# Routing and scattering of tokens moved from a stage of its own into the attention loop of a gated cross-attention and mixture-of-experts block

### Which function is being tuned?

```
# x: 64 batches of 128 tokens of width 128; ctx: 77 context rows of width 64 per batch; 16 heads of 8
x = x + tanh(g_xattn) * attention(layernorm(x), ctx, ctx)       # softmax(q k / sqrt(8)) v, then Wo, bo
xn = layernorm(x)
gate = softmax(xn @ Wg + bg)                                    # 8 experts
topk_scores, topk_idx = top_k(gate, 2)
topk_scores = topk_scores / (sum(topk_scores) + 1e-08)
for e in range(8):                                              # W1: 128 x 512, W2: 512 x 128
    y = gelu(xn @ W1[e] + b1[e]) @ W2[e] + b2[e]
    output += y * combine_w[..., e]                             # zero for experts that were not picked
x = x + tanh(g_ffn) * output
```

### What does the change do?

Routing is done for a group of eight batches inside the loop. With the last logits of a group at hand, VectorE does its 26 routing steps (on 8 x 8 values per partition) in the steps of the loop with index 5, 6, 7, 0 and 1 modulo 8, ScalarE its exponential at index 5, and PE its counts, now nine small matmuls into a free part of a scores bank, at index 1. A running `base` per expert takes the place of the prefix sums over all batches: each expert owns a region of 8448 rows in `routed`, so that a row's place is known without the totals. ScalarE writes the normalized rows of a batch into its buffer with a lag of 17 steps, VectorE their labels, and GpSimd scatters them in the loop with a lag of 18 steps. The loop has 82 steps past batch 0 in place of 69, three turns of eight are unrolled ahead of it instead of one, and the clearing DMAs go; instead SyncE fills 256 rows behind each expert's last row. A tile's first row is read from a table by a register load.

```diff
+    REGION = B * T + TILE
+    ROUTE = 26
...
-        routed = nc.dram_tensor("routed", (TILES * TILE, D + 1), F32, kind="Internal").ap()
+        routed = nc.dram_tensor("routed", (E * REGION + 2 * TILE, D + 1), F32, kind="Internal").ap()
...
-        logits = sb("logits", [T, B, E])
-        probs = sb("probs", [T, B, E])
+        logits = sb("logits", [T, XB, E])
+        shifted = sb("shifted", [T, XB, E])
...
+        top_now = sb("top_now", [T, XB, 2])
+        top = sb("top", [T, B, 2])
+        onehot = sb("onehot", [T, XB, 2, E])
+        chosen = sb("chosen", [T, XB + 1, E], BF16)
...
-        place = sb("place", [T, B, E])
-        slot_f = sb("slot_f", [T, B, 2])
-        slots = sb("slots", [T, B, 2], I32)
+        base = sb("base", [T, E])
...
+        labels = sb("labels", [T, XB, 2, 2], I32)
+        scale_now = sb("scale_now", [T, XB])
+        shift_now = sb("shift_now", [T, XB])
+        nrow = sb("nrow", [T, ROWS_DEEP, 2, D + 2])
...
+        count_ps = s_ps[:, 2, CH * LK + 8:CH * LK + 8 + (XB + 1) * E]
...
         FIRST = -CB
-        LAST_STEP = B + 5
-        ALL_CONSTS = 12
-        TURNS = (B - XB) // XB - 1
+        LAST_STEP = B + 18
+        ALL_CONSTS = 15
+        START = 3
+        TURNS = B // XB - 1 - START
         KM_IN = 16 * HEADS
-        CLEAR = TILES // 2 // TURNS
         def steps(eng, step):
-            for k in range(FIRST, XB):
+            for k in range(FIRST, START * XB):
                 step(k, k % XB, k // XB)
             with eng.Fori(0, TURNS) as i:
                 for u in range(XB):
-                    step(i * XB + (XB + u), u, i + 1)
+                    step(i * XB + (START * XB + u), u, i + START)
             for k in range(B - XB, LAST_STEP):
...
+        def group(u, turn):
+            return turn - 1 if u >= 5 else turn - 2
+        def has_group(k, u):
+            return (u >= 5 or u <= 1) and (not isinstance(k, int) or 0 <= group(u, k // XB) < B // XB)
+        def row_of(u, turn, lag):
+            j = (u - lag) % XB
+            g = turn - 2 if u >= lag - 2 * XB else turn - 3
+            return g, j, j % ROWS_DEEP, g * (XB // ROWS_DEEP) + j // ROWS_DEEP
...
+            sp.wait_ge(const_made, ALL_CONSTS)
+            for u in range(2):
+                sp.dma_start(routed[E * REGION + u * TILE:E * REGION + (u + 1) * TILE, :].rearrange(
+                    "(p s) d -> p s d", s=SUB), empty[:, u]).then_inc(filled, 16)
+            sp.wait_ge(fill_known, 1)
+            for e in range(E):
+                row = sp.value_load(fill_row[0:1, e:e + 1], min_val=0, max_val=E * REGION - TILE)
+                sp.dma_start(routed[bass.ds(row, TILE), :].rearrange("(p s) d -> p s d", s=SUB),
+                             empty[:, e % 2]).then_inc(filled, 16)
+            sp.wait_ge(filled, 16 * (E + 2))
+            sp.wait_ge(table_done, 1)
             for u in range(ROWS_DEEP):
                 sp.wait_ge(scattered[u], 32 * (B // ROWS_DEEP))
             def load_tile(i, u):
+                row = sp.value_load(tile_row[0:1, i:i + 1] if isinstance(i, int) else tile_row[0:1, bass.ds(i, 1)],
+                                    min_val=0, max_val=E * REGION + TILE)
                 if not isinstance(i, int):
                     sp.wait_ge(xgT_ps, i - 1)
                     sp.wait_ge(row_first_done, i - 1)
-                sp.dma_start(xg[:, u], routed[bass.ds(i * TILE, TILE), :].rearrange("(p s) d -> p s d", s=SUB)).then_inc(xg_in[u], 16)
+                sp.dma_start(xg[:, u], routed[bass.ds(row, TILE), :].rearrange("(p s) d -> p s d", s=SUB)).then_inc(xg_in[u], 16)
...
-                if isinstance(k, int):
-                    routing_consts(k)
-            steps(pool, step)
-            pool.wait_ge(cleared, 16 * 2 * TURNS)
-            with pool.Fori(0, B // ROWS_DEEP) as i:
-                for u in range(ROWS_DEEP):
-                    b = i * ROWS_DEEP + u
-                    pool.wait_ge(row_done, b * 3 + 3)
+                if has(k, 18):
+                    b = k - 18
+                    _, _, d, _ = row_of(u, turn, 18)
+                    pool.wait_ge(row_x, b + 1)
+                    pool.wait_ge(row_label, b + 1)
                     nc.gpsimd.sem_inc(pool_passed)
                     for c in range(2):
                         nc.gpsimd.indirect_dma_start(
-                            out=routed, out_offset=bass.IndirectOffsetOnAxis(ap=slot_now[:, u, c:c + 1], axis=0),
-                            in_=nrow[:, u, c, :], in_offset=None).then_inc(scattered[u], 16)
+                            out=routed, out_offset=bass.IndirectOffsetOnAxis(
+                                ap=nrow[:, d, c, D + 1:D + 2].bitcast(I32), axis=0),
+                            in_=nrow[:, d, c, 0:D + 1], in_offset=None).then_inc(scattered[d], 16)
...
-                if isinstance(k, int):
-                    if k == -1:
-                        scale_projection()
-                    if k == 6:
-                        act.wait_ge(const_made, ALL_CONSTS)
-                elif u in (2, 6):
-                    v = u // 4
-                    act.dma_start(routed.rearrange("(i u p s) d -> u p i (s d)", u=2, p=128, s=SUB)[
-                                      v, :, bass.ds(turn * CLEAR - CLEAR, CLEAR), :],
-                                  empty[:, v].rearrange("p s d -> p (s d)").unsqueeze(1).broadcast_to(
-                                      [128, CLEAR, SUB * (D + 1)])).then_inc(cleared, 16)
+                if has_group(k, u) and u == 5:
+                    g = group(u, turn)
+                    act.wait_ge(route, g * ROUTE + 2)
+                    nc.scalar.activation(probs[:, :, :], shifted[:, :, :], ACT.Exp).then_inc(gate_exp, 1)
+                if has(k, 17):
+                    g, j, d, uses = row_of(u, turn, 17)
+                    act.wait_ge(route, g * ROUTE + ROUTE)
+                    at(act, scattered[d], uses * 32)
+                    nc.scalar.activation(nrow[:, d, :, 0:D], xs[:, k - 17, :].unsqueeze(1).broadcast_to([T, 2, D]),
+                                         ACT.Identity, bias=shift_now[:, j:j + 1],
+                                         scale=scale_now[:, j:j + 1]).then_inc(row_x, 1)
+                if isinstance(k, int) and k == -1:
+                    scale_projection()
...
+                def routing(g):
+                    first = g * ROUTE
+                    if u == 5:
+                        if isinstance(g, int) and g == 0:
+                            dve.wait_ge(const_made, ALL_CONSTS)
+                        dve.wait_ge(logit_done, g * XB + XB)
+                        at(dve, route, first)
+                        nc.vector.tensor_reduce(group_stat[:, :], logits[:, :, :], AX.X, ALU.max).then_inc(route, 1)
+                        dve.wait_ge(route, first + 1)
+                        nc.vector.tensor_tensor(shifted[:, :, :], logits[:, :, :], over_experts(group_stat[:, :]),
+                                                ALU.subtract).then_inc(route, 1)
+                    if u == 6:
+                        dve.wait_ge(gate_exp, g + 1)
+                        nc.vector.tensor_reduce(group_stat[:, :], probs[:, :, :], AX.X, ALU.add).then_inc(route, 1)
+                        dve.wait_ge(route, first + 3)
+                        nc.vector.reciprocal(group_stat[:, :], group_stat[:, :]).then_inc(route, 1)
+                        dve.wait_ge(route, first + 4)
+                        nc.vector.tensor_tensor(probs[:, :, :], probs[:, :, :], over_experts(group_stat[:, :]),
+                                                ALU.mult).then_inc(route, 1)
+                        dve.wait_ge(route, first + 5)
+                        nc.vector.tensor_reduce(top_now[:, :, 0], probs[:, :, :], AX.X, ALU.max).then_inc(route, 1)
+                        dve.wait_ge(route, first + 6)
+                        nc.vector.tensor_tensor(onehot[:, :, 0, :], probs[:, :, :], over_experts(top_now[:, :, 0]),
+                                                ALU.is_equal).then_inc(route, 1)
+                        dve.wait_ge(route, first + 7)
+                        nc.vector.tensor_tensor(onehot[:, :, 0, :], onehot[:, :, 0, :], ranks, ALU.mult).then_inc(route, 1)
+                    if u == 7:
...
+                        nc.vector.tensor_tensor(onehot[:, :, 1, :], onehot[:, :, 1, :], over_experts(group_stat[:, :]),
+                                                ALU.is_equal).then_inc(route, 1)
+                        dve.wait_ge(route, first + 16)
+                        at(dve, count_done, g)
+                        nc.vector.tensor_tensor(chosen[:, 0:XB, :], onehot[:, :, 0, :], onehot[:, :, 1, :],
+                                                ALU.add).then_inc(route, 1)
+                        nc.vector.tensor_copy(top[:, bass.ds(g * XB, XB), :], top_now[:, :, :]).then_inc(route, 1)
+                    if u == 1:
+                        dve.wait_ge(route, first + 20)
```

(192 more changed lines are left out.)

21 lines of the change are left out of this document (4 added, 17 removed).

### Where does the old version spend its time?

One profiled execution on the slowest core, in us unless ns is written; L12 is line 12 of the kernel. 1 busy time (PEld: TensorE's weight loads), 2 busy tenths in 40 slices (PEclk: granted clock), 3 DMA queues, 4 the chain that ended last, 5 costly groups with the idle time before them and its releaser, 6 DMA issues.

```text
span 921.7 us, 22172 instructions
## 1 busy us (share of the span) xinstructions
PE 650.5 (71%) x6162; PEld 562.5 (61%) x6162; DVE 558.8 (61%) x1876; ACT 400.8 (43%) x997; POOL 425.0 (46%) x559
## 2 busy tenths in 40 slices
PE   3899999999999999992000000009999999999900
PEld 2677777777777777771000000009999999999900
DVE  5477776776767766766622222245666666766568
ACT  1466666666666666662000000005555555555400
POOL 1233333334333333331277777763555555556510
PEclk9999999999999999996555555558999999999955
DMA  3212212121515251200011111112222222222279
GB/s 77 45 19 53 61 32 72 50 73 50 164 50 164 52 139 49 39 2 0 17 52 52 53 54 52 52 49 56 72 79 78 74 78 77 77 72 80 63 250 306
DMA packets 90020, 67.52 MB, mean 73 GB/s; under 512 B 34946, under 2 KB 83588, under 8 KB 89988
## 3 DMA queue, kind: packets, MB, share of 16 engines
q1 hardware_dynamic: 62112, 35.25, 15.4%
q0 software_dynamic: 8704, 17.91, 6.0%
q10 hardware_dynamic: 19172, 13.98, 4.8%
HBM read 30.46 MB, written 31.60 MB: 67 GB/s over the span
## 4 chain that ended last, share of the span: by engine, by line
PE 67%; issue 11%; POOL 9%; DVE 7%; DMA 3%; SPq 1%; DVEq 1%; ACT 1%; POOLq 0%
PE pair_ps L1142 14%; POOL routed L484 9%; PE pair_ps L998 7%; PE av_ps L1014 5%; PE s_ps L976 4%; PE s_ps L988 4%; PE s_ps L1131 4%; PE s_ps L1133 4%; PE s_ps L1132 4%; PE av_ps L1011 3%; PE misc_ps L1082 3%; PE pair_ps L1062 2%; PE misc_ps L1039 2%; PE misc_ps L1118 2%; PE misc_ps L1046 2%
## 5 line engine op out<-in xcount | busy, mean ns | idle before, releaser
L496 POOL DMA_INDIRECT expert_out<-late,row_now x144 | 142.1, 987 | 118.3 <-DVE late L911 94.3
L448 POOL TENSOR_TENSOR rstd<-mean_var,half_power 128x2 f32 (+1 forms) x69 | 48.3, 700 | 252.1 <-DVE mean_var L713 252.1
L1118 PE MATMUL misc_ps<-ident,late 128*128 128x128 f32 x144 | 28.4, 279 | 185.0 <-DMA late<-routed 183.9
L484 POOL DMA_INDIRECT routed<-late,slot_now x128 | 127.2, 994 | 68.4 <-issue 35.4
L621 ACT ACTIVATE late<-s_ps,late 128x256 f32<-128x256 f32 x288 | 113.1, 476 | 76.1 <-PE s_ps L1133 76.1
L1142 PE MATMUL pair_ps<-late 128*128 128x128 f32 x1152 | 140.3, 275 | 0.0
L1142 PEld LDWEIGHTS pair_ps<-late 128*128 128x128 f32 x1152 | 135.1, 192 | 0.1
L1118 PEld LDWEIGHTS misc_ps<-ident,late 128*128 128x128 f32 x144 | 18.3, 145 | 186.4 <-issue 185.9
L612 ACT ACTIVATE km<-misc_ps 128x256 fp32r<-128x256 f32 x72 | 27.8, 386 | 224.3 <-PE misc_ps L1118 224.3
L661 DVE TENSOR_REDUCE mx<-s_ps 128x8 fp32r<-128x616 f32 x128 | 102.1, 798 | 36.9 <-PE s_ps L976 34.2
L540 ACT ACTIVATE pt<-pair_ps 128x512 f32<-128x512 f32 x128 | 76.5, 597 | 65.7 <-PE pair_ps L998 65.6
(11 more groups left out here) (146 smaller groups left out, 1520.9 us busy)
## 6 DMA issues: line engine op xcount, KB each, us to landing
routed<-empty ACTq DMA_DIRECT2D x12, 774.0 KB, 5.2
late<-routed SPq DMA_DIRECT2D x72, 129.0 KB, 2.1
late<-expert_out SPq DMA_DIRECT2D x16, 512.0 KB, 5.7
km<-kst SPq DMA_DIRECT2D x256, 19.2 KB
xs<-in_x SPq DMA_DIRECT2D x8, 512.0 KB, 4.7
arena<-in_L_ffn_W SPq DMA_DIRECT2D x2, 2048.0 KB, 9.3
out_x<-xs ACTq DMA_DIRECT2D x16, 256.0 KB, 5.5
expert_out<-late,row_now POOLq DMA_INDIRECT x144
```

The lines of the kernel that those rows point to most:

```text
L484: nc.gpsimd.indirect_dma_start(out=routed, out_offset=bass.IndirectOffsetOnAxis(ap=slot_now[:, u, c:c + 1], axis=0), in_=nrow[:, u, c, :], ...
L496: nc.gpsimd.indirect_dma_start(out=expert_out, out_offset=bass.IndirectOffsetOnAxis(ap=row_now[:, u, s_:s_ + 1], axis=0), in_=yb[:, u, s_, ...
```

### How long did it take before?

| | |
|---|---|
| time, median of 3 runs | 923.08 us (922.95 to 923.4) |
| profiled execution | 923.43 us, span 921.7 us |
| PE busy | 650.5 us, 71% |
| PE weight loads busy | 562.5 us, 61% |
| DVE (VectorE) busy | 558.8 us, 61% |
| ACT (ScalarE) busy | 400.8 us, 43% |
| POOL (GpSimd) busy | 425.0 us, 46% |
| DMA | 67.52 MB, mean 73 GB/s |

### Faster or slower?

New time over old: 0.871, so faster.

The changed kernel takes 803.06 us (median of 4 runs, 800.59 to 807.19), against 923.02 us: a ratio of 0.871, 95% interval 0.8685 to 0.8735, so 120 us less. The profiled execution took 807.19 us, with a span of 805.4 us; it was the longest of the four, 4.1 us above their median. The forecast was 782 us, in a range of 768 to 804 us.

What follows compares the result with a forecast made beforehand. The prediction took a serial chain of VectorE routing, then 128 GpSimd scatters, to bound the kernel between attention and experts; 923 - 153 (first tile earlier) + 12 (slower loop) = 782 us, expert stage unchanged, range 768 to 804 us.

Steps and rivals of the forecast that it cites:

- the stage in between: Between attention and first expert tile: a serial chain of routing, then 128 scatters of 1.30 us; first tile starts 153 us earlier.
- The tail: After attention: 32 scatters remain, 41 us, then 7 us for table, weights, padding fill and first load; first tile at 469 us.
- GpSimd in the loop: Attention loop: GpSimd waits 3.5 us per step, two scatters cost 2.6 us, so they fit.
- The way to the other side: Attention loop: scatters or routing hold up each of 64 steps by 2.5 us or more, about 930 us; chance slower 0.01.
- The slower loop: Attention loop: VectorE's 26 small operations and PE's count matmuls cost 1.5 us per group, 12 us over eight groups.

### Why was the prediction right about the stage in between, and short on the loop?

**The main cause of the gain.** The kernel takes 120 us less because the routing and most of the 128 scatters moved out of a stage of their own into the attention loop. The prediction read the stage between attention and experts as a serial chain of 128 scatters on GpSimd, 1.30 us each, and expected all but the last 32 to move under attention. (One scatter from the next takes 1.26 us; the mean of 1.30 us holds a single issue of 5.20 us.) In the kernel before, routing, scatters and the first load took 204.5 us between the last attention output and the first expert tile; in the changed kernel the same stretch takes 53.6 us, 151.0 us less. That GpSimd's issuing was the bound is shown by a third scatter per batch in the kernel before: 64 more took 80.9 us more, 1.26 us each.

**The tail.** Forecast were 51 us from the end of attention to the first tile (418 to 469 us on the clock of the kernel before), and thus a gain of 153 us; measured are 53.6 us and 151.0 us. Behind the last attention output (453.4 us) came 34 scatters, not 32, from 454.0 to 500.7 us; between the first three pairs of these GpSimd still had work for the last batches, and the other scatters followed each other every 1.26 us. The first tile began 6.3 us behind the end of the last scatter; 7 us were estimated.

**GpSimd in the loop.** The prediction said that two scatters fit into the 3.5 us per step in which GpSimd waited. They did: in the changed kernel it still waits, 95.1 us over 39 times between 100 and 400 us. A turn of eight batches takes 48.8 us in the kernel before; of the changed kernel's turns ahead of its hardware loop, the one with routing alone took 50.2 us and the one with scatters too 50.8 us. The way to the other side that the prediction named, each of 64 steps held up by 2.5 us or more, did not come: attention grew by 36.0 us, 0.6 us per step.

**The slower loop, the step that missed.** The prediction put 12 us on it, 1.5 us per group of eight, for VectorE's routing operations and the counts of PE. Attention ended 36.0 us later. Two runs of the changed kernel split this. With 48 semaphore increments of VectorE ahead of the loop, which move where its body lies, VectorE's idle stretches at the jump back vanish and attention ends 18.2 us later than in the kernel before. With VectorE alone unrolled it ends 13.1 us later, and PE waits 2.2 us per turn for logits that VectorE delivers behind its routing. So the term that was foreseen was short by 1 us of what the routing costs with VectorE unrolled, and by 6 us of what it costs in the loop as it is written. The other 17.8 us of the profiled execution were not in the sum at all: after each jump back VectorE has to load instructions anew. (By the medians the stretches cost 14.3 us and the whole of VectorE's loop 17.7 us, as the profiled execution of the changed kernel was 4.1 us above its median.) That 803.06 us still lies in the range of 768 to 804 us, 1 us from its end, is luck: the range had room for this size, and the prediction no term for its cause.

The timeline of the changed kernel at one such jump (start us, us, engine, line, operation, idle before and releaser):

```profile
282.24 0.16 DVE L902 COPY nrow<-labels 128x4 int32<-128x4 int32 x1
...
283.32 0.43 PE L1117 MATMUL av_ps<-pt,late 128*32 128x128 f32 x8
285.75 0.80 DVE L708 TENSOR_REDUCE mx<-s_ps 128x8 fp32r<-128x616 f32 x1 [3.36 <-issue]
286.47 0.28 DVE L716 COPY pt<-pair_ps 104x128 f32<-104x128 f32 x1
...
286.88 0.47 PE L1168 MATMUL pair_ps<-ident,xn 128*128 128x128 f32 x1 [3.13 <-DVE pt L716]
```

VectorE's branch is at 282.1 us, its next tensor operation at 285.75 us, and DMAs that load 8192 bytes of instructions each start at 283.8, 286.2 and 288.6 us. PE runs dry for 3.13 us, and meanwhile its clock falls, as the windows around it show (window, its length, busy us of PE, PEld, DVE, ACT and POOL, granted clock, DMA share, GB/s):

```profile
280.00:286.00 6.00, 3.67 (x43) 2.77 (x41) 2.52 (x12) 3.01 (x7) 2.47 (x4) 1.00 0.13 37
286.00:288.00 2.00, 1.12 (x5) 1.12 (x6) 1.75 (x6) 0.19 (x1) 0.33 (x1) 0.50 0.01 4
288.00:290.00 2.00, 2.00 (x15) 1.39 (x14) 1.08 (x5) 1.43 (x4) 1.67 (x4) 0.50 0.02 4
290.00:292.00 2.00, 2.00 (x11) 1.97 (x10) 0.75 (x4) 0.92 (x3) 1.53 (x3) 0.50 0.00 0
292.00:294.00 2.00, 2.00 (x27) 1.74 (x26) 1.83 (x8) 1.47 (x5) 0.82 (x1) 0.79 0.21 66
294.00:296.00 2.00, 2.00 (x31) 1.47 (x24) 1.64 (x6) 0.73 (x2) 0.00 (x0) 1.00 0.00 0
```

From 286.0 us on, while PE stands still, the granted clock is 0.50, the 1.2 GHz level, for about 6.8 us, and then again 1.00, the 2.4 GHz level. The page "TensorE: Matmul & The Clock Gate" of the Trainium skill, Part 1, says that the gate follows how busy PE has been lately; this trace agrees.

**What decides it.** Not the routing work: with VectorE unrolled the kernel does the same operations and took 785.4 us in place of 803.1 us. Not the loops of the other engines: with all of them unrolled and VectorE looped it took 800.3 us, with the stretches (3.1 to 3.6 us) still there. Not the length of the body alone: the kernel before, with 64 semaphore increments more in the body (339 instructions against 341 of the changed kernel), had no stretch. It is where the body lies against the blocks of 128 instructions in which VectorE's instructions are loaded. 48 increments ahead of the loop, which move the body from four blocks into three, took the changed kernel from 803.1 to 788.8 us; 66 ahead of the loop of the kernel before with the longer body, which move that body from three blocks into four, took it from 930.9 to 948.9 us (one execution each) and brought five turns of 52.9 to 54.9 us in place of 50.4 us.

The Trainium skill has a rule on this in "Runtime: NRT & Kernel Launch", section "Instruction fetch mechanics": an engine holds 512 instructions (TensorE 2048), refilled in blocks of 256, and a taken branch whose target is outside the current two blocks waits for a fetch. The traces agree that a jump back can wait for a fetch although the body is shorter than 512, and they differ on the size: VectorE's loads were of 8192 bytes and came every 128 instructions. The bodies that spanned three such blocks (275, 339 and 341 instructions) looped without a stretch and those that spanned four (341 and 339) did not, so in these runs the room for a loop of VectorE is three blocks, 384 instructions from the start of a block.

**What stays open.** In three of the four looped turns the clock also fell for 3.4 us; one of these falls came after PE had waited 1.26 us for the logits, in the step with six routing operations. With VectorE unrolled, waits of up to 1.2 us for the same logits brought no fall. With the loop moved by 48 instructions two such falls stayed, but they are not all that makes that kernel 3.4 us slower than the unrolled one: its two turns without a fall were 1.0 and 1.1 us longer too. A part of the loop's price is probably VectorE's register operations, which its unrolled steps do not have. The kernel before with the longer body hints at the same, as it took 930.9 us looped, without a stretch, and 921.4 us with VectorE unrolled, while PE's waits for VectorE's `pt` went from 9.0 us to 1.6 us. No run changes these operations alone.

### What carries over to other kernels?

A stage in which one engine issues small DMAs one after another is priced by count times the distance of two issues (here 1.26 us), and it can be hidden under a stage in which that engine waits; what stays is the share whose inputs arrive last (here 34 of 128). When a looped body grows, count its instructions on each engine and where it begins: at an idle stretch with no releaser right behind a branch, look whether instruction loads follow, and try to unroll that engine alone or to shift its loop. A wait can cost a busy TensorE more than its length: here, with 3.1 us of it, the clock went to half for 6.8 us.

### What did the runs show of the hardware that was not expected?

- VectorE's instructions are loaded in 8192 bytes, 128 instructions, as it passes every 128th; each load took 0.3 to 0.7 us in the changed kernel. A jump back out of the fourth block left VectorE idle for 3.1 to 3.6 us.
- 48 semaphore increments that nothing waits for, ahead of a loop, made a kernel 14.3 us faster; 66 made another 18.0 us slower.
- GpSimd's indirect DMA of 128 rows took the same time under a busy VectorE in the loop (mean 1004 ns over the 128) as in the quiet stage before (994 ns). One operation of VectorE did hold it up: in the kernel before, an issue that began with a tensor_tensor of 4.43 us on 128 x 4096 values took 5.20 us in place of 0.96 us and ended 0.8 us behind it.
